# Moving ten elementwise steps per sequence from VectorE to GpSimd in a fused two-layer adapter kernel

## The chip, the cores and the metric

The kernel runs on one core of a Trainium2 chip. The metric is device time in microseconds (us) of one execution. Before the change three executions took 510.02, 510.29 and 511.91 us; the median is 510.29.

## The reference

The input `x` is 8 sequences of 256 tokens, 1024 wide, in float32. Two layers are applied, each as `x = x + ffn(cond(x))`:

```python
# layer 0
base   = x @ W0.T
logits = x @ Wr0.T + 5.0 * one_hot(lang_id)           # 8 experts
gates  = softmax over the top 2 of logits
cond   = base + 2.0 * sum_e gates[e] * (x @ A0c[e].T) @ B0[e].T     # rank 16
x      = x + top1(cond @ route_w.T) * (cond @ A0f[e].T) @ Bw[e].T   # e: the top expert
# layer 1
cond   = x @ W1.T + b1 + 2.0 * (x @ lora_As[slot]) @ lora_Bs[slot]
h      = cond @ W_base.T + b_base + 2.0 * (top 2 softmax gates over 8 experts, rank 16 adapters A1, B1)
x      = x + h
```

Inside layer 0 the output of `cond` only enters the small ffn, so its weights can be folded into small matrices. In layer 1 the two large matrices can be multiplied with each other once.

## The kernel before, in words

A prologue of some 190 us multiplies the weights together and leaves three things in SBUF: `C0` for layer 0, `Mdir` (256 columns that are multiplied directly) and `G` (the other 920 columns, arranged as seven right factors for one level of Strassen's scheme). Every matrix is kept as a high part (float32 rounded to TensorE's fast format) and a low part (the rest), and each product is three matmuls: high by high, high by low, low by high (`three`, lines 1354 to 1358). ScalarE makes a high part by a copy (line 624), VectorE the low part by a subtraction (`lo`, line 877).

After that `slot(b, ...)` runs once per sequence b on each engine: slot 0, a loop of two rounds with two slots each (slots 1 to 4), and slots 5 to 7. The instructions of each engine run in the order written, and semaphores tie the engines together. A slot does the layer-1 work of sequence b and the layer-0 work of sequence b+1, two token tiles (`a`, `a+1`) of 128 tokens each:

- TensorE: `small0` (layer-0 product of a tile; its result `p0` feeds the gates), then 44 steps of main work: 16 direct ones on `Mdir` and 28 Strassen ones on `G`. Between them stand short pieces: the transpose of `hg` (`turn_small(hg_ready, ...)`), `add_lora0`, `turn_hs`, `adapter`, `lora` in six parts, and `ffn0` in four groups, each of which needs `x1_add` of the group before it (they share the bank `x1w`).
- VectorE: `gates0` (about a dozen short instructions on 8 columns that end in `hg`), `top1`, `gates1`, sums into `ybuf` (`keep_p16`, `keep_p15`, `keep_p167`, `y_c21`, `y_c22`, `y_c12`), `x1_add` (adds the layer-0 result into `x_raw`), block transposes of newly loaded `x` (`turn_x`), and low parts.
- The left factors of Strassen's scheme come from the four 128x512 quarters of `x_raw`, A11, A12 (first half of the tile) and A21, A22 (second half): S1 = A21+A22, S2 = S1-A11, S3 = A11-A21, S4 = A12-S2. `s_sums` makes them in place (lines 1060 to 1074), ScalarE's `s_part` their high halves, VectorE's `s_part` (S1, S2) and `s_lo_part` (S3, S4) their low halves. TensorE waits for `s12_lo` before its second product and for `s34_lo` before its sixth and seventh.
- SyncE issues DMAs in its own order: `load_as`, the first half of the next `x` tile pair after `s_raw`, `load_e`, the second half after `s34_lo`, `load_f`, the two stores.
- GpSimd has only work of the prologue, among it `xT_lo_part(2, 0, ...)` (line 598) and four subtractions for `G_raw` (lines 602 to 607). It has nothing to do in the slots.

Two buffers `x_raw0` and `x_raw1` take turns.

Of the kernel before, what the change touches and what calls it, by code (L numbers as in the profile page):

```python
# [6 lines left out]
F32 = mybir.dt.float32  # L7
# [3 lines left out]
ALU = mybir.AluOpType  # L11
# [12 lines left out]
def adaln_ffn(nc, x, lang_ids, slot_ids, W0, Wr0, A0c, B0, route_w, A0f, Bw, W1, b1, lora_As, lora_Bs,  # L24
# [31 lines left out]
    with ctx:  # L56
# [335 lines left out]
        def _(sp):  # L392
# [124 lines left out]
            def slot_dmas(b, turn, last, more_x):  # L517
# [5 lines left out]
                if not last:  # L523
                    load_as(b + 1, True)
                if more_x:

                    sp.wait_ge(s_raw, b * 4 + 4)
                    load_x(b * 2 + 4, 0, x_raw[turn])
                if not last:
                    sp.wait_ge(z1_done, m + 2)  # L530
                    load_e(b + 1)
                if more_x:

                    sp.wait_ge(s34_lo, b * 2 + 2)
                    load_x(b * 2 + 5, 1, x_raw[turn])
                if not last:
# [27 lines left out]
        def _(gp):  # L564
# [27 lines left out]
            def xT_lo_part(t, half, raw):  # L592
                for h in range(2):
                    gp.wait_ge(xT_hi, t * 2 + h + 1)
                    sub(half_of(xT[1], h), raw_block(raw, half, h), half_of(xT[0], h).bitcast(F32)).then_inc(xT_lo, 1)

            gp.wait_ge(x_turned, 1)
            xT_lo_part(2, 0, x_raw[1])
# [9 lines left out]
            gp.wait_ge(m_done, 3 * K)  # L608
            gp.memset(Fbuf[:, :].bitcast(F32), 0.0).then_inc(memsets_done, 1)


        @block.scalar
        def _(act):
# [74 lines left out]
            def s_part(q, turn, nth):  # L688
                name = ("S1", "S2", "S3", "S4")[nth]
                if nth < 2:  # L690

                    wait_earlier(act, p_done, q * 7 - 1 + nth if not isinstance(q, int) or q > 0 else 0)
                elif nth == 2:
                    act.wait_ge(h1_done, q * 2 + 2)
                else:
                    act.wait_ge(p_done, q * 7 + 1)
                j = (1, 1, 0, 1)[nth]
                hi_half(s_raw, q * 4 + (1, 3, 2, 4)[nth], left_of(turn)[name][:, 0, :], raw_block(x_raw[turn], 1, j), s_hi)

# [174 lines left out]
        def _(dve):  # L874
# [174 lines left out]

            def xT_lo_part(t, half, raw):  # L1050
                for h in range(2):
                    dve.wait_ge(xT_hi, t * 2 + h + 1)
                    lo(half_of(xT[1], h), raw_block(raw, half, h), half_of(xT[0], h)).then_inc(xT_lo, 1)

            def s_lo_part(q, turn, n):
                left = left_of(turn)[("S3", "S4")[n]]
                dve.wait_ge(s_hi, q * 4 + 3 + n)
                lo(left[:, 1, :], raw_block(x_raw[turn], 1, n), left[:, 0, :]).then_inc(s34_lo, 1)

            def s_sums(q, turn, nths):  # L1060
                raw = x_raw[turn]
                A11r, A12r, A21r, A22r = (raw_block(raw, i, j) for i in range(2) for j in range(2))
                for nth in nths:
                    if nth == 0:
                        dve.wait_ge(a_lo, q * 4 + 4)
                        dve.tensor_tensor(A22r, A21r, A22r, ALU.add).then_inc(s_raw, 1)
                    elif nth == 1:
                        dve.tensor_tensor(A21r, A11r, A21r, ALU.subtract).then_inc(s_raw, 1)
                    elif nth == 2:
                        dve.wait_ge(s12_lo, q * 2 + 1)  # L1070
                        dve.tensor_tensor(A22r, A22r, A11r, ALU.subtract).then_inc(s_raw, 1)
                    else:
                        dve.wait_ge(s12_lo, q * 2 + 2)
                        dve.tensor_tensor(A22r, A12r, A22r, ALU.subtract).then_inc(s_raw, 1)

            def add_y(tile, part, bank, base, ready):
# [187 lines left out]
            for nth, which in enumerate((T1, T3, T2, T4)):  # L1264
                dve.wait_ge(g3_hi, nth + 5)
                lo_right(3, which, right_raw(3, which), g3_lo)
            s_sums(0, 0, (0, 1))
            s_part(0, 0, 0)
            s_sums(0, 0, (2,))


            def slot(b, turn, has_a, has_n):
                m, a, n, q = b * 2, b * 2 + 2, b * 2 + 4, b + 1
                raw = x_raw[1 - turn]

                if has_a:
                    gates0(a, q)
                s_part(b, turn, 1)
                s_sums(b, turn, (3,))
                hs_part(m, 0)  # L1280
                if has_a:
                    hgT_part(a)
                    xT_lo_part(a + 1, 1, raw)
                hs_part(m + 1, 1)
# [7 lines left out]
                keep_p16(b)  # L1292
                s_lo_part(b, turn, 0)
                s_lo_part(b, turn, 1)
                if has_a:
# [8 lines left out]
                if has_a:  # L1304
                    whT_part(a + 1, 1)
                if has_a:
                    x1_add(q, 0, raw)
                    x1_add(q, 1, raw)
                    x1_add(q, 2, raw)
                if has_n:  # L1310
                    xT_lo_part(n, 0, x_raw[turn])
                if has_a:
                    a_part(q, 1 - turn, 0)
                keep_p167(b)
                if has_a:
# [3 lines left out]
                    a_part(q, 1 - turn, 3)  # L1319
                if has_a:  # L1320
                    s_sums(q, 1 - turn, (0, 1))
                y_c21(b)
                y_c22(b)
                if has_a:
                    as_part(q)
                    s_part(q, 1 - turn, 0)
                    s_sums(q, 1 - turn, (2,))
                y_c12(b)
                if has_n:
                    dve.wait_ge(x_in[1], b * 64 + 64)  # L1330
                    turn_x(1, x_raw[turn])
            slot(0, 0, True, True)
# [9 lines left out]
        def _(pe):  # L1342
# [180 lines left out]
            def slot(b, turn, has_a, has_n, first=False):  # L1523
# [87 lines left out]
                pe.wait_ge(as_lo, b + 1)  # L1611
                late = 6 if first else 0
                main_to(14 + late)
                if has_a:
                    turn_small(hg_ready, a + 1, pt_hg, hg[:, :], thg_done)
                main_to(17 + late)
                if has_a:
                    add_lora0(a)
                turn_hs(m)
                main_to(19 + late)  # L1620
                adapter(m, 0)
                turn_hs(m + 1)
                main_to(21 + late)
                adapter(m + 1, 1)
                if has_a:
                    turn_small(wh_ready, a + 1, pt_wh, wh[:, :], twh_done)
                main_to(22 + late)
                if has_a:
                    small0(a + 1, main_tile)
                main_to(24 + late)  # L1630
                if has_a:
# [21 lines left out]
                if has_a:  # L1653
                    pe.wait_ge(whT_lo, a + 2)
                    pe.wait_ge(y_act, b * 3 + 1)
                    for g in range(4):
                        if g:
                            pe.wait_ge(x1_sum, q * 4 + g)
                        ffn0(q, g, x1w)
                        main_to(39 + g)  # L1660
                        if g < 2:
                            lora(m + 1, 1, g)
                if not has_a:
                    lora(m + 1, 1, 0)
                    lora(m + 1, 1, 1)
                main_to(43)
# [34 lines left out]
```

## Time and profile before

| | |
|---|---|
| median of three executions | 510.29 us |
| profiled execution | 511.91 us, its span 510.1 us |
| TensorE busy | 482.2 us (95%) |
| VectorE busy | 347.3 us (68%) |
| ScalarE busy | 154.3 us (30%) |
| GpSimd busy | 17.4 us (3%) |

The span is the time from the first to the last instruction of the profiled execution. The busy shares are of the span. A matmul's busy time contains its way through the array, so consecutive matmuls overlap and their starts tell more than their durations. In a timeline row the first number is the start and the second the duration, both in us; brackets at the end hold the idle time of the engine before the instruction and what ended it.

### The profile page before, as it was taken

To read this page: it belongs to the slowest core of one execution; us is meant where nothing else is said; L and a number is where in the kernel's file an instruction comes from. 1 tells how busy PE (TensorE), PEld (TensorE's weight loads), DVE (VectorE), ACT (ScalarE), POOL (GpSimd) and SP (SyncE) were. 2 spreads that over 40 slices of the span, in tenths; PEclk is the share of its full clock that TensorE was granted. 3 is DMA by queue.
4 is the path that set the end of the run, shared out by engine and by line. 5 is a ranking of instruction groups with operands and counts; after the bars stand their busy time and mean duration, and the time that the engine had idled before them with its cause. 6 is when DMAs were issued, how large, how long until landed. Compare 5 with 4: busy or idle time off the path is not lost.

```text
span 510.1 us, 8514 instructions
## 1 busy us (share of the span) xinstructions
PE 482.2 (95%) x2911; PEld 433.7 (85%) x2911; DVE 347.3 (68%) x997; ACT 154.3 (30%) x339; POOL 17.4 (3%) x24
## 2 busy tenths in 40 slices
PE   6999999999999999799999998999999999999795
PEld 4987898999998898688988987888988988898785
DVE  3736855484769598659859748758867876974552
ACT  4445530232313543123314223313323322322120
POOL 2040000000000500000000000000000000000000
PEclk9999999999999999899999999999999999999898
DMA  8974817211113013204113223221420520200202
GB/s 251 345 237 165 243 54 159 94 42 42 41 42 87 4 23 44 42 11 121 30 31 105 44 42 105 44 41 57 89 42 15 132 42 16 89 3 1 98 1 83
DMA packets 88277, 40.28 MB, mean 79 GB/s; under 512 B 68488, under 2 KB 82322, under 8 KB 88111
## 3 DMA queue, kind: packets, MB, share of 16 engines
q1 hardware_dynamic: 87966, 39.25, 28.9%
q0 software_dynamic: 272, 0.56, 0.5%
q8 instruction: 19, 0.31, 0.2%
q14 instruction: 20, 0.16, 0.1%
HBM read 28.64 MB, written 11.16 MB: 78 GB/s over the span
## 4 chain that ended last, share of the span: by engine, by line
PE 67%; DVE 23%; issue 4%; ACT 2%; DMA 2%; DVEq 0%; SPq 0%; ACTq 0%
PE banks L1356 19%; PE banks L1358 19%; PE banks L1357 18%; DVE left L877 5%; PE banks L1370 3%; PE banks L1351 3%; DVE ybuf L1078 3%; DVE x_raw L925 2%; DVE G L877 2%; DVE xTlo L877 1%; PE banks L1596 1%; DVE b_acc L1175 1%; DMA wraw<-in_L_cond_W_dram 1%; ACT left L624 1%; DMA fe_lo_dram<-fe_keep_lo 1%
## 5 line engine op out<-in xcount | busy, mean ns | idle before, releaser
L1356 PE MATMUL banks<-G,left 128*128 128x460 f32 x224 | 88.4, 395 | 0.3 <-DVE left L877 0.3
L1357 PE MATMUL banks<-G,left 128*128 128x460 f32 x224 | 83.5, 373 | 0.0
L1358 PE MATMUL banks<-G,left 128*128 128x460 f32 x224 | 83.3, 372 | 0.0
L1356 PE MATMUL banks<-WbThi,ws_hi 128*128 128x460 f32 (+1 forms) x216 | 75.2, 348 | 0.5 <-DVE Mdir L877 0.5
L1358 PE MATMUL banks<-WbThi,ws_lo 128*128 128x460 f32 (+1 forms) x216 | 73.3, 339 | 0.0
L1357 PE MATMUL banks<-WbTlo,ws_hi 128*128 128x460 f32 (+1 forms) x216 | 73.1, 338 | 0.0
L624 ACT ACTIVATE left<-x_raw 128x512 fp32r<-128x512 f32 x64 | 38.7, 628 | 70.8 <-DVE x_raw L1037 29.1
L1356 PEld LDWEIGHTS banks<-G,left 128*128 128x128 f32 x224 | 42.6, 190 | 5.2 <-DVE left L877 0.5
L1358 PEld LDWEIGHTS banks<-G,left 128*128 128x128 f32 x224 | 42.4, 189 | 4.6
L1357 PEld LDWEIGHTS banks<-G,left 128*128 128x128 f32 x224 | 42.6, 190 | 2.5
L1356 PEld LDWEIGHTS banks<-WbThi,ws_hi 128*128 128x128 f32 x216 | 40.6, 188 | 3.7 <-DVE ws_lo L877 0.6
L1357 PEld LDWEIGHTS banks<-WbTlo,ws_hi 128*128 128x128 f32 x216 | 40.8, 189 | 3.3
L1356 PE MATMUL banks<-Mdir,left 128*128 128x256 f32 x128 | 37.9, 296 | 5.9 <-DVE Mdir L877 5.9
L877 DVE SCALAR_TENSOR_TENSOR left<-x_raw,left 128x512 fp32r<-128x512 f32 x64 | 42.5, 684 | 1.2 <-ACT left L624 0.7
L1358 PEld LDWEIGHTS banks<-WbThi,ws_lo 128*128 128x128 f32 x216 | 40.7, 188 | 3.1
L1037 DVE TENSOR_TENSOR x_raw<-banks,x_raw 128x512 f32<-128x512 f32 x28 | 19.3, 689 | 27.1 <-PE banks L1358 27.1
L1358 PE MATMUL banks<-Mdir,left 128*128 128x256 f32 x128 | 36.7, 287 | 0.0
L1357 PE MATMUL banks<-Mdir,left 128*128 128x256 f32 x128 | 36.7, 287 | 0.0
L1078 DVE TENSOR_TENSOR ybuf<-banks,ybuf 128x460 f32<-128x460 f32 x48 | 29.5, 626 | 7.6 <-PE banks L1358 6.0
L1356 PE MATMUL banks<-C0hi,xThi 128*128 128x272 f32 x112 | 32.2, 288 | 0.2 <-DVE ws_lo L877 0.2
L1358 PE MATMUL banks<-C0hi,xTlo 128*128 128x272 f32 x112 | 32.2, 288 | 0.0
L1357 PE MATMUL banks<-C0lo,xThi 128*128 128x272 f32 x112 | 32.2, 287 | 0.0
(211 smaller groups left out, 970.4 us busy)
## 6 DMA issues: line engine op xcount, KB each, us to landing
out_dram<-ybuf SPq DMA_DIRECT2D x15, 512.0 KB, 2.7
x_raw<-in_x_dram SPq DMA_DIRECT2D x56, 128.0 KB, 3.7
x_raw<-in_L_cond_W_dram SPq DMA_DIRECT2D x10, 512.0 KB, 5.5
wraw<-in_L_cond_W_dram SPq DMA_DIRECT2D x6, 512.0 KB, 3.9
wraw<-in_L_ffn_W_base_dram SPq DMA_DIRECT2D x4, 512.0 KB, 6.2
x_raw<-in_L_ffn_W_base_dram SPq DMA_DIRECT2D x4, 512.0 KB, 6.6
xin_first<-in_x_dram SPq DMA_DIRECT2D x1, 1024.0 KB, 8.0
x1T_dram<-xin_first SPq DMA_DIRECT2D x1, 1024.0 KB, 4.0
```

The lines of the kernel that those rows point to most:

```text
L624: act.activation(dst, src, ACT.Copy).then_inc(ready, 1)
L877: return dve.scalar_tensor_tensor(out=out_, in0=src, scalar=scale, in1=hi.bitcast(F32), op0=ALU.mult, op1=ALU.subtract)
L925: dve.transpose(tile, tile).then_inc(x_turned, 1)
L1037: dve.tensor_tensor(raw_quarter(raw, g), by_half(x1w), raw_quarter(raw, g), ALU.add).then_inc(x1_sum, 1)
L1078: return dve.tensor_tensor(ybuf[tile][:, y0:y0 + n], bank, base, ALU.add).then_inc(ready, 1)
L1175: dve.scalar_tensor_tensor(out=b_acc[:, c0:c0 + w], in0=Wb_of[c][n][:, k, :].bitcast(F32), scalar=bcol[:, k:k + 1], in1=b_acc[:, c0:c0 + w ...
L1351: ins = pe.transpose(unit_bank(q)[:, col:col + width], src, ident[0:kp, 0:kp])
L1356: pe.matmul(out_, l[0], r[0], start=start, stop=False, **kw)
L1357: pe.matmul(out_, l[0], r[1], start=False, stop=False, **kw)
L1358: return pe.matmul(out_, l[1], r[0], start=False, stop=stop, **kw)
L1370: ins = pe.matmul(banks[:, k, 0:2 * RC], w, R0T[:, j, :], start=j == 0 and n == 0, stop=j == K - 1 and n == 1)
L1596: pe.matmul(y, hsT[half][:, :], Fbuf[:, s], start=False, stop=True, skip_group_check=True)\
```

## The change

The four sums of `s_sums`, the four low parts of `xT` (two calls of `xT_lo_part`) and the two of `s_lo_part` go from VectorE to GpSimd, as a new `slot` of GpSimd. With it:

- S4 is written over A12 instead of over S2, so the fourth sum no longer waits for S2's low part. The load of the first half of the next tile then waits for `s34_lo` too, and both halves are issued together.
- VectorE's `s_part(b, turn, 1)` (low part of S2) stands ahead of `gates0(a, q)`; the transpose of the second half goes from the slot's end to before the `x1_add`s.
- TensorE's short pieces come one to two steps earlier (`hg` after 12 steps instead of 14), in the first slot up to eight steps earlier (`late` is gone); the lora parts 0 and 1 of the second tile stand after 42 steps instead of between the `ffn0` groups.

```diff
--- before.py
+++ after.py
@@ SyncE, slot_dmas
                     load_as(b + 1, True)
-                if more_x:
-
-                    sp.wait_ge(s_raw, b * 4 + 4)
-                    load_x(b * 2 + 4, 0, x_raw[turn])
-                if not last:
                     sp.wait_ge(z1_done, m + 2)
                     load_e(b + 1)
                 if more_x:
 
                     sp.wait_ge(s34_lo, b * 2 + 2)
-                    load_x(b * 2 + 5, 1, x_raw[turn])
+                    for half in range(2):
+                        load_x(b * 2 + 4 + half, half, x_raw[turn])
@@ GpSimd
+            def s_sums(q, turn):
+                raw = x_raw[turn]
+                gp.wait_ge(a_lo, q * 4 + 4)
+                gp.tensor_tensor(raw_block(raw, 1, 1), raw_block(raw, 1, 0), raw_block(raw, 1, 1), ALU.add)\
+                  .then_inc(s_raw, 1)
+                gp.wait_ge(s_raw, q * 4 + 1)
+                sub(raw_block(raw, 1, 0), raw_block(raw, 0, 0), raw_block(raw, 1, 0)).then_inc(s_raw, 1)
+                gp.wait_ge(s12_lo, q * 2 + 1)
+                sub(raw_block(raw, 1, 1), raw_block(raw, 1, 1), raw_block(raw, 0, 0)).then_inc(s_raw, 1)
+                gp.wait_ge(s_raw, q * 4 + 3)
+                sub(raw_block(raw, 0, 1), raw_block(raw, 0, 1), raw_block(raw, 1, 1)).then_inc(s_raw, 1)
+
+            def s_lo_part(q, turn, n):
+                left = left_of(turn)[("S3", "S4")[n]]
+                gp.wait_ge(s_hi, q * 4 + 3 + n)
+                sub(left[:, 1, :], raw_block(x_raw[turn], 1 - n, n), left[:, 0, :].bitcast(F32)).then_inc(s34_lo, 1)
...
+            s_sums(0, 0)
+
+            def slot(b, turn, has_a, has_n):
+                a, n, q = b * 2 + 2, b * 2 + 4, b + 1
+                if has_a:
+                    xT_lo_part(a + 1, 1, x_raw[1 - turn])
+                s_lo_part(b, turn, 0)
+                s_lo_part(b, turn, 1)
+                if has_n:
+                    xT_lo_part(n, 0, x_raw[turn])
+                if has_a:
+                    s_sums(q, 1 - turn)
@@ VectorE, slot
+                s_part(b, turn, 1)
                 if has_a:
                     gates0(a, q)
-                s_part(b, turn, 1)
-                s_sums(b, turn, (3,))
                 hs_part(m, 0)
                 if has_a:
                     hgT_part(a)
-                    xT_lo_part(a + 1, 1, raw)
...
                 keep_p16(b)
-                s_lo_part(b, turn, 0)
-                s_lo_part(b, turn, 1)
...
+                if has_n:
+                    dve.wait_ge(x_in[1], b * 64 + 64)
+                    turn_x(1, x_raw[turn])
                 if has_a:
                     x1_add(q, 0, raw)
                     x1_add(q, 1, raw)
                     x1_add(q, 2, raw)
-                if has_n:
-                    xT_lo_part(n, 0, x_raw[turn])
-                if has_a:
                     a_part(q, 1 - turn, 0)
                 keep_p167(b)
...
-                if has_a:
-                    s_sums(q, 1 - turn, (0, 1))
                 y_c21(b)
                 y_c22(b)
                 if has_a:
                     as_part(q)
                     s_part(q, 1 - turn, 0)
-                    s_sums(q, 1 - turn, (2,))
                 y_c12(b)
-                if has_n:
-                    dve.wait_ge(x_in[1], b * 64 + 64)
-                    turn_x(1, x_raw[turn])
@@ TensorE, slot
-                late = 6 if first else 0
-                main_to(14 + late)
+                main_to(12)
                 if has_a:
                     turn_small(hg_ready, a + 1, pt_hg, hg[:, :], thg_done)
-                main_to(17 + late)
+                main_to(15)
                 if has_a:
                     add_lora0(a)
+                main_to(16)
                 turn_hs(m)
-                main_to(19 + late)
+                main_to(18)
                 adapter(m, 0)
                 turn_hs(m + 1)
-                main_to(21 + late)
+                main_to(20)
                 adapter(m + 1, 1)
...
-                main_to(22 + late)
+                main_to(21)
                 if has_a:
                     small0(a + 1, main_tile)
-                main_to(24 + late)
+                main_to(24)
...
                         ffn0(q, g, x1w)
                         main_to(39 + g)
-                        if g < 2:
-                            lora(m + 1, 1, g)
-                if not has_a:
-                    lora(m + 1, 1, 0)
-                    lora(m + 1, 1, 1)
+                main_to(42)
+                lora(m + 1, 1, 0)
+                lora(m + 1, 1, 1)
                 main_to(43)
```

## Rows read from the trace of the kernel before

**Rows 1.** Busy time by stretch (start:end, length, engines, clock, DMA); granted clock over 40 slices.
```profile
core 0: us, PE busy (x) PEld busy (x) DVE busy (x) ACT busy (x) POOL busy (x), PEclk, DMA share, GB/s
238.90:279.40 40.50, 39.50 (x245) 35.45 (x245) 30.53 (x102) 11.73 (x29) 0.00 (x0) 1.00 0.28 60
474.00:482.00 8.00, 7.11 (x47) 7.11 (x48) 4.43 (x10) 0.63 (x1) 0.00 (x0) 0.79 0.33 131
...
PEclk9999999999999999899999999999999999999898
```
**Rows 2.** Waits of TensorE and its weight load, 195 to 510 us: total, times, longest.
```profile
PE banks L1405 <- DVE hg L941: 5.2, 3, 3.0
...
PEld banks L1356 <- DVE hgTlo L877: 6.0, 13, 0.6
```
**Rows 3.** Instruction groups by form: busy us, mean ns of one, idle before.
```profile
L590 POOL TENSOR_TENSOR xTlo<-x_raw,xThi 128x512 fp32r<-128x512 f32 x2 | 2.5, 1288 | 125.9 <-ACT xThi L624 125.9
...
L877 DVE SCALAR_TENSOR_TENSOR left<-x_raw,left 128x512 fp32r<-128x512 f32 x64 | 42.5, 684 | 1.2 <-ACT left L624 0.7
```
**Rows 4.** Timelines of GpSimd and VectorE near 165 and 174 us; last, one tile's durations.
```profile
173.40 1.18 POOL L590 TENSOR_TENSOR G_raw<-m_raw 128x460 f32<-128x460 f32 x1
173.82 1.25 DVE L877 SCALAR_TENSOR_TENSOR G<-m_raw,G 128x460 fp32r<-128x460 f32 x1
174.54 1.57 POOL L590 TENSOR_TENSOR G_raw<-m_raw,G_raw 128x460 f32<-128x460 f32 x1
...
165.33 0.64 DVE L877 SCALAR_TENSOR_TENSOR Mdir<-asraw,Mdir 128x128 fp32r<-128x128 f32 x1
...
L877 DVE SCALAR_TENSOR_TENSOR Mdir<-asraw,Mdir x2: 280/280/281, 354.4 to 394.8; 128x128 fp32r<-128x128 f32 x2
```
**Rows 5.** Timeline where slot 2 ends and slot 3 begins, 299 to 313 us.
```profile
299.44 0.28 PE L1356 MATMUL banks<-whThi,BwThi 128*128 128x256 f32 x1
...
303.39 0.29 PE L1356 MATMUL banks<-whThi,BwThi 128*128 128x256 f32 x1
...
304.30 0.69 DVE L1037 TENSOR_TENSOR x_raw<-banks,x_raw 128x512 f32<-128x512 f32 x1 [1.47 <-PE banks L1358]
...
305.05 0.38 PE L1356 MATMUL banks<-whThi,BwThi 128*128 128x256 f32 x1 [0.15 <-DVE x_raw L1037]
...
307.39 0.19 PEld L1356 LDWEIGHTS banks<-ws_hi,wzThi 128*128 128x128 f32 x1 [0.52 <-DVE ybuf L1078]
...
308.96 0.28 PE L1356 MATMUL banks<-C0hi,xThi 128*128 128x272 f32 x1
...
312.69 0.38 PE L1356 MATMUL banks<-Mdir,left 128*128 128x256 f32 x1 [0.56 <-DVE Mdir L877]
```
**Rows 6.** Timelines of the transposes of `hg` in slot 2 and the gates of slot 3.
```profile
277.52 0.33 PE L1405 MATMUL banks<-ident,hg 128*128 128x128 f32 x1
...
291.46 0.27 PE L1405 MATMUL banks<-ident,hg 128*128 128x128 f32 x1
...
317.16 0.17 DVE L946 TENSOR_TENSOR lgc<-banks,bias 128x8 f32<-128x8 f32 x1 [1.58 <-issue]
...
317.83 1.13 ACT L624 ACTIVATE xThi<-x_raw 128x512 fp32r<-128x512 f32 x2
...
319.02 0.17 DVE L977 TENSOR_TENSOR gc<-gac,gbc 128x8 f32<-128x8 f32 x1
...
319.57 0.33 PE L1405 MATMUL banks<-ident,hg 128*128 128x128 f32 x1 [1.67 <-DVE hg L941]
```
**Rows 7.** Timeline of the first slot.
```profile
189.76 0.68 DVE L1066 TENSOR_TENSOR x_raw<-x_raw 128x512 f32<-128x512 f32 x1
...
190.37 0.28 PE L1356 MATMUL banks<-Mdir,left 128*128 128x256 f32 x1
...
209.01 0.30 PE L1405 MATMUL banks<-ident,hg 128*128 128x128 f32 x1 [3.04 <-DVE hg L941]
```
**Rows 8.** Timeline of TensorE where the last slot begins.
```profile
474.89 0.39 PE L1356 MATMUL banks<-Mdir,left 128*128 128x256 f32 x1 [2.74 <-DVE Mdir L877]
```
**Rows 9.** Timeline of SyncE's queue: the load of half a tile pair.
```profile
279.00 2.98 SPq L400 DMA_DIRECT2D x_raw<-in_x_dram  x4
```

More of the change, by code:

```diff
@@ L609, in _ @@
             gp.memset(Fbuf[:, :].bitcast(F32), 0.0).then_inc(memsets_done, 1)
+            s_sums(0, 0)
[9 more added lines that the diff above has]
+                    s_sums(q, 1 - turn)
+            slot(0, 0, True, True)
+            with gp.Fori(0, 2) as i:
+                for turn in (1, 0):
+                    slot(i * 2 + 2 - turn, turn, True, True)
+            slot(NB - 3, 1, True, True)
+            slot(NB - 2, 0, True, False)
+            slot(NB - 1, 1, False, False)
         @block.scalar
@@ L696, in s_part @@
                     act.wait_ge(p_done, q * 7 + 1)
-                j = (1, 1, 0, 1)[nth]
-                hi_half(s_raw, q * 4 + (1, 3, 2, 4)[nth], left_of(turn)[name][:, 0, :], raw_block(x_raw[turn], 1, j), s_hi)
+                i, j = ((1, 1), (1, 1), (1, 0), (0, 1))[nth]
+                hi_half(s_raw, q * 4 + (1, 3, 2, 4)[nth], left_of(turn)[name][:, 0, :], raw_block(x_raw[turn], i, j), s_hi)
             def keep_p1(b):
@@ L1048, in s_part @@
                 lo(left[:, 1, :], raw_block(x_raw[turn], 1, 1), left[:, 0, :]).then_inc(s12_lo, 1)
[L1050 to L1074, printed above, removed]
             def add_y(tile, part, bank, base, ready):
@@ L1266, in _ @@
                 lo_right(3, which, right_raw(3, which), g3_lo)
-            s_sums(0, 0, (0, 1))
             s_part(0, 0, 0)
-            s_sums(0, 0, (2,))
             def slot(b, turn, has_a, has_n):
```

## The prediction, made before the change was run

> **What bounds the kernel now.** I read four views: busy time by stretch, who waited for whom on TensorE, the timeline where a slot ends, and, for the engine that is to take over work, the instructions of GpSimd (POOL). In the loop over the eight sequences a slot repeats about every 40.4 us, TensorE is busy 39.5 us of it, VectorE 30.5 us and GpSimd not at all [rows 1]. So TensorE's list of work sets the time, and an edit is worth only what it takes from TensorE's waits or adds to them. The waits that are left all end on VectorE: three on `hg` (5.2 us) and thirteen short ones of the weight load on `hgTlo` (6.0 us) [rows 2]. In the timeline of a slot's end the reader sees four: TensorE waits before the last lora part (0.52 us at 307.39), before the first direct product (0.56 us at 312.69, for the low part of `Mdir`), before `hg` (0.2 us in a usual slot, 1.67 us at 319.57, where VectorE first lost 1.58 us at the loop's edge), and before the last `ffn0` group [rows 5, 6]. Two are outside the pattern: 3.04 us in the first slot (209.01) and 2.74 us before the last (474.89), and a granted clock of 0.79 over 8 us follows the latter [rows 7, 8, 1]; the page's clock line shows a lower digit at the former too.
>
> **What moves.** Per slot, ten operations of 128x512 leave VectorE (four sums, four low parts of `xT`, two of S3 and S4), each 0.68 us long and about 0.6 from start to start [rows 3]: 6 us less. On GpSimd the same operation takes 1.29 us [rows 3], 13 us per slot on an engine that is idle for 40. Capacity is no problem on either side. What decides is the chain that ends each slot, since three of the four sums lie in it, and whether the two engines disturb each other.
>
> They do. GpSimd's subtraction that starts at 173.40 takes 1.18 and ends at 174.58. VectorE's subtraction of two SBUF tensors starts at 173.82 and needs 1.25 us, so it ends 0.49 after GpSimd's; GpSimd's next then needs 1.57 [rows 4]. They take turns, each waiting for the other's whole instruction. A smaller one, `Mdir<-asraw,Mdir` (128x128), took 0.64 beside GpSimd where two undisturbed ones take 0.28 [rows 4]. By the Trainium skill ("SBUF — State Buffer", SBUF: two separate sides) the two engines share a port pair under an exclusive lock, which a VectorE instruction with two SBUF inputs also wants; by that rule, the rows agree, and the change is worth less than VectorE's relief suggests.
>
> **The slot's end, worked from E, the start of the fourth `ffn0` group (305.05).** TensorE today needs 3.91 us from E to `small0` at 308.96, of which 0.4 is the wait at 307.39 [rows 5]. The new order moves two lora parts (1.23 us) behind E, and `c_kept` is then long there: 3.91 - 0.4 + 1.23 = E+4.74. `small0` takes 3.03 (308.96 to 312.69 less the wait and a restart), so the direct products may start at E+7.77; twelve of them at 0.357 (14 in 312.69 to 319.57 less the wait) end at E+12.05, where TensorE now wants `hg`.
> VectorE: `x1_add` of group 3 starts 0.91 to 1.0 after its group (303.39 to 304.30) and ends at E+1.7; ScalarE's two high halves end at E+2.9; the last low part ends at E+3.7. GpSimd's first sum: E+3.8 to 5.1. ScalarE's S1 half to 5.75; the second sum holds the port to 6.35, so the low part of S1 runs 6.35 to 6.9 instead of from 5.8. Third sum 6.95 to 8.2, S2 half to 8.87, the fourth sum holds the port to 9.45, so the low part of S2 ends at about 10.05 and `gates0` starts at g = E+9.95 (0.6 start to start). The S2 part now stands ahead of the gates; that is what it costs.
> Undisturbed, `hg` reaches TensorE 2.41 after g (317.16 to 319.57) [rows 6]. But ScalarE starts `xThi` 0.67 after g, and its first half lets GpSimd's `xT` low part start at g+1.4 and hold the port to g+2.68; the gate's two-input sum, due at g+1.86 (319.02) [rows 6], waits for it. The rest of the chain takes 0.55, so `hg` is there at g+3.23 = E+13.15: TensorE waits X = 1.1 us.
> From `hg` to the next E (277.52 to 305.05, 27.53): two direct products more (+0.71), the wait for `hgTlo` gone (-0.4), and E earlier by 0.63, because the `ffn0` groups now follow each other at the 1.66 us that `x1_add` allows (303.39 to 305.05) where the first two took 3.95 [rows 5, 6]. That is a cost hidden in a gain: the loras that filled those gaps are now behind them.
> Today E to `hg` is 14.52 with the loop's edge and 12.9 without. A usual crossing thus changes by 12.05 + X - 12.9 + 0.71 - 0.4 - 0.63 = **X - 1.2**, with X = 1.1 about -0.1 us. There are five, and a sixth, out of the first slot, at about -0.4: -0.9 together. The loop's edge (1.58 us on VectorE) falls into the time in which the S2 part waits for GpSimd anyway: -1.6 once, what is late next there being the fourth sum.
>
> **First slot.** `late` goes, so TensorE stands still where it starts its thirteenth step today (190.37), instead of doing eight more steps before it wants `hg`. VectorE reaches the S1 part at 189.76, where its first sum stands [rows 7], since the two first sums were done on GpSimd before; 190.45, third sum to 191.8, fourth to 193.07, S2 part to 193.6, gates and the blocked sum 3.1: `hg` at 196.6. From there to the second `hg` a usual slot takes 13.94 (277.52 to 291.46), here -0.44 for the wait and +0.71: 210.8 against 209.01 [rows 6, 7]. **+1.8 us**, with a low clock after either wait, so that cancels.
>
> **Last slot.** No `small0` stands ahead of it. `Mdir`'s low part comes after the lora's ybuf sum (E+4.9) and waits for the first GpSimd sum: TensorE starts at E+5.35 instead of about E+6.45: -1.1, -0.3 from the stretch before, and the wait shrinks from 2.74 to about 0.6, after which I expect no low clock: 8 x 0.21 = 1.7 [rows 1, 8]. **-3.0 us.**
>
> **At no cost.** The x loads are issued at `hg`+8, behind S4's low part; four issues take 2.98 us [rows 9], so even with as long again for landing the first half is there at `hg`+14, and VectorE turns it at `hg`+15. If that cover were gone, each us late would delay VectorE's work on the second token tile. GpSimd's own loop edge has no row; between nothing and VectorE's 1.58 us I take either, because GpSimd idles 1.9 us there (E+9.45 to g+1.4). The turn of the second half falls into the 1.3 us that VectorE idles ahead of the first `x1_add`.
>
> **Sum.** +1.8 - 0.9 - 1.6 - 3.0 = -3.7 us. The profiled execution was timed at 511.91 (span 510.1), 1.6 above the median of 510.29; the same step from the median gives **506.5 us**.
>
> **Rivals.**
> (a) *The gates hardly meet GpSimd* (X = 0: short instructions slip in, or the sums start later than I think they must). For it: the gate's sum reads eight columns only. Against: the 128x128 one waited [rows 4]. Each crossing gains 1.1 more (6.6) and the first slot 1.1: 510.3 - 3.7 - 7.7 = 499.
> (b) *Slower: the gates and GpSimd's two `xT` operations take turns.* Place: between the gate's two scaled comparisons (g+1.54) and its sum. If the second comparison must also wait for the port (to g+2.68), GpSimd's second operation goes next (to g+3.97) and the gate's sum after it: `hg` at g+4.5, X = 2.4. It decides above X = 1.2 per crossing. For it: the strict turns of rows 4. Against: a comparison reads one SBUF tensor and no row shows such a one beside GpSimd. Seven times +1.3: 510.3 - 3.7 + 9.1 = 515.7, more if the clock falls after such waits. The Trainium skill ("VectorE: DVE Perf Modes", The perf-mode tier table) gives fp32 one-tensor operations in SBUF a double rate by both ports; by the lock that makes them wait too, which is this rival. No row here decides it.
> (c) *Nothing moves by what can be told*: each GpSimd hand-over costs 0.2 us more than I took; three lie in the chain, X = 1.7, and the saving at the ends is eaten: 510.
>
> **Chances.** Forecast (503.5 to 509.5) 0.5, (a) 0.2, (b) 0.2, (c) 0.1. Two runs of this kernel tell apart about 0.5%, that is 507.7 and 512.9. Of the forecast's case 0.35 lies below 507.7; faster 0.55, within 0.25, slower 0.2. Range 500 to 515.
>
> **What would show it.** In the changed profile: GpSimd at 1.3 us per operation, ten per slot; `hg` waited for by about 1 us in every slot, and its releaser VectorE; the gate's sum starting on time but lasting over 0.8 us; no wait for `Mdir` in a usual slot, and 0.6 us before the last; three gaps of 0.3 us between `ffn0` groups; a wait of some 6 us at step 12 of the first slot. If the gate's sum takes 0.17 there, (a) holds; if a comparison takes over 1 us, (b). A wait of VectorE on the x loads would prove the cover wrong.

## The result: 3.0% slower, and the profile after the change

The changed kernel takes 526.19 us (median of four, 525.72 to 526.41) against 510.77 for the one before (the three executions named at the start and a fourth of 511.26): a ratio of 1.030, 95% interval 1.028 to 1.032. The forecast was 506.5 us in 500 to 515. The profiled execution was timed at 525.70 us, its span 523.9.

TensorE's waits for `hg`, from the list of waits of the changed kernel (total us, times, longest), answer to [rows 2]; the weight load's wait for `hgTlo` is gone, as forecast.

```profile
PE banks L1399 <- DVE hg L973: 23.0, 7, 7.5
...
PEld banks L1350 <- DVE x_raw L1069: 11.5, 21, 0.6
```

`hg` went from 5.2 us in 3 waits to 23.0 in 7: one in every slot that has layer-0 work. The instruction groups (busy us, mean ns) answer to [rows 3] and show who became slow:

```profile
L586 POOL TENSOR_TENSOR xTlo<-x_raw,xThi 128x512 fp32r<-128x512 f32 x28 | 35.2, 1278 | 193.6 <-ACT xThi L656 193.6
...
L909 DVE SCALAR_TENSOR_TENSOR left<-x_raw,left 128x512 fp32r<-128x512 f32 x48 | 39.4, 835 | 18.3 <-ACT left L656 17.8
...
L1003 DVE TENSOR_SCALAR gac<-iota,ixfc,wc 128x8 f32<-128x8 f32 x16 | 11.8, 738 | 0.0
L1006 DVE TENSOR_SCALAR gbc<-iota,ixfc,wc 128x8 f32<-128x8 f32 x16 | 11.7, 731 | 0.0
...
L1009 DVE TENSOR_TENSOR gc<-gac,gbc 128x8 f32<-128x8 f32 x16 | 2.7, 168 | 0.6
```

GpSimd's operations cost what [rows 3] said. VectorE's low parts grew from 684 to 835 ns in the mean. The surprise is the two comparisons `gac` and `gbc` of eight columns each: 0.73 us in the mean of 16. The sum `gc`, which I expected to be held, takes 0.17.

The timeline of one slot's end, in which E is 269.98 (start us, duration us; brackets: idle before, and who ended it), answers to [rows 5, 6]:

```profile
269.98 0.39 PE L1350 MATMUL banks<-whThi,BwThi 128*128 128x256 f32 x1
...
273.76 1.29 POOL L596 TENSOR_TENSOR x_raw<-x_raw 128x512 f32<-128x512 f32 x1 [11.29 <-DVE left L909]
...
274.81 0.28 PE L1350 MATMUL banks<-C0hi,xThi 128*128 128x272 f32 x1
...
275.13 1.29 POOL L586 TENSOR_TENSOR x_raw<-x_raw 128x512 f32<-128x512 f32 x1
...
275.75 1.22 DVE L909 SCALAR_TENSOR_TENSOR left<-x_raw,left 128x512 fp32r<-128x512 f32 x1 [0.54 <-ACT left L656]
...
277.80 0.28 PE L1350 MATMUL banks<-Mdir,left 128*128 128x256 f32 x1
...
280.18 0.15 DVE L978 TENSOR_TENSOR lgc<-banks,bias 128x8 f32<-128x8 f32 x1
...
281.51 1.33 DVE L1003 TENSOR_SCALAR gac<-iota,ixfc,wc 128x8 f32<-128x8 f32 x1
281.54 2.50 POOL L586 TENSOR_TENSOR xTlo<-x_raw,xThi 128x512 fp32r<-128x512 f32 x2 [1.83 <-ACT xThi L656]
282.76 1.30 DVE L1006 TENSOR_SCALAR gbc<-iota,ixfc,wc 128x8 f32<-128x8 f32 x1
284.10 0.17 DVE L1009 TENSOR_TENSOR gc<-gac,gbc 128x8 f32<-128x8 f32 x1
284.63 0.29 DVE L973 TENSOR_TENSOR hg<-banks,gc 128x128 f32<-128x128 f32 x1 [0.37 <-DVE gc L1009]
...
284.98 0.33 PE L1399 MATMUL banks<-ident,hg 128*128 128x128 f32 x1 [2.79 <-DVE hg L973]
```

The reader is to see the two `xT` operations of GpSimd (281.54 to 284.04) and under each of them one comparison: the first ends with the first operation, the second with the second. When the sum's turn comes, GpSimd has nothing left. `hg` reaches TensorE at g+4.80 (g, the gates' first instruction, is 280.18), where the gates of the kernel before took 2.41 [rows 6]; in the other slots it is g+4.45 to g+4.80.

Two slots from `hg` to `hg`, then the stretch behind the first slot's wait and that behind the wait at 284.98, by windows (engines' busy time, then the granted clock), answer to [rows 1]:

```profile
core 0: us, PE busy (x) PEld busy (x) DVE busy (x) ACT busy (x) POOL busy (x), PEclk, DMA share, GB/s
...
242.57:284.98 42.41, 39.16 (x244) 35.43 (x245) 31.09 (x92) 11.68 (x29) 12.76 (x10) 1.00 0.34 58
284.98:328.38 43.40, 40.48 (x244) 36.98 (x245) 29.50 (x92) 11.69 (x29) 12.80 (x10) 0.96 0.31 56
198.03:206.00 7.97, 7.96 (x36) 7.52 (x37) 3.20 (x17) 1.56 (x6) 1.29 (x1) 0.64 0.00 0
...
285.00:290.00 5.00, 5.00 (x26) 4.82 (x26) 1.77 (x10) 1.07 (x3) 1.13 (x1) 0.66 0.00 2
```

A slot takes 42.4 us instead of 40.4, and about 43.5 where the granted clock falls behind the wait: 0.66 over 285 to 290, a mixture of the two levels (1.0 is 2.4 GHz, 0.5 is 1.2).

### The profile page after: what moved, and what is told of

The parts are those of the page before. It is cut to its first block, busy times and chain, and to the rows that moved or that the text cites. A ratio compares the mean times of both kernels' runs of the same rounds, so it can differ in the third digit from the quotient of the medians.

```text
span 523.9 us, 8531 instructions
## 1 busy us (share of the span) xinstructions
PE 483.9 (92%) x2911; PEld 438.3 (84%) x2911; DVE 341.3 (65%) x923; ACT 154.1 (29%) x339; POOL 112.0 (21%) x98
## 4 chain that ended last, share of the span: by engine, by line
PE 48%; issue 24%; DVE 13%; POOL 8%; ACT 3%; DMA 2%; SPq 0%; POOLq 0%; DVEq 0%; ACTq 0%
PE banks L1350 13%; PE banks L1352 13%; PE banks L1351 13%; PE banks L1364 3%; PE banks L1345 3%; POOL x_raw L586 3%; DVE left L909 2%; POOL xTlo L586 2%; POOL left L586 2%; DVE G L909 2%; POOL x_raw L596 1%; ACT left L656 1%; DVE gbc L1006 1%; DVE b_acc L1181 1%; DVE x_raw L1069 1%
## 5 line engine op out<-in xcount | busy, mean ns | idle before, releaser
L1350 PE MATMUL banks<-G,left 128*128 128x460 f32 x224 | 89.9, 401 | 0.0
L1351 PE MATMUL banks<-G,left 128*128 128x460 f32 x224 | 84.5, 377 | 0.0
L1352 PE MATMUL banks<-G,left 128*128 128x460 f32 x224 | 83.8, 374 | 0.0
L586 POOL TENSOR_TENSOR xTlo<-x_raw,xThi 128x512 fp32r<-128x512 f32 x28 | 35.2, 1278 | 193.6 <-ACT xThi L656 193.6
L909 DVE SCALAR_TENSOR_TENSOR left<-x_raw,left 128x512 fp32r<-128x512 f32 x48 | 39.4, 835 | 18.3 <-ACT left L656 17.8
L1350 PEld LDWEIGHTS banks<-G,left 128*128 128x128 f32 x224 | 43.4, 194 | 5.1 <-DVE wzTlo L909 0.2
L1352 PEld LDWEIGHTS banks<-G,left 128*128 128x128 f32 x224 | 43.1, 192 | 4.8
L1351 PEld LDWEIGHTS banks<-G,left 128*128 128x128 f32 x224 | 43.4, 194 | 2.6
L586 POOL TENSOR_TENSOR x_raw<-x_raw 128x512 f32<-128x512 f32 x24 | 31.0, 1290 | 9.4 <-DVE left L909 8.2
L586 POOL TENSOR_TENSOR left<-x_raw,left 128x512 fp32r<-128x512 f32 x16 | 20.7, 1294 | 54.4 <-ACT left L656 54.4
```

The costliest lines, as they stand in the source:

```text
L586: return gp.tensor_tensor(out_, a, b, ALU.subtract)
L909: return dve.scalar_tensor_tensor(out=out_, in0=src, scalar=scale, in1=hi.bitcast(F32), op0=ALU.mult, op1=ALU.subtract)
L1350: pe.matmul(out_, l[0], r[0], start=start, stop=False, **kw)
L1351: pe.matmul(out_, l[0], r[1], start=False, stop=False, **kw)
L1352: return pe.matmul(out_, l[1], r[0], start=False, stop=stop, **kw)
```

## Experiments

Medians of four to eight executions; a ratio is to the kernel before on the same chip, with its 95% interval. A usual slot is neither the first nor the one behind the loop's edge: there b1, f1, f2 and f4 wait for `hg` 2.3, 1.5, 1.7 and 1.0 us. The lines shown come from one profiled execution of each kernel; that of a2 was its fastest (526.1), as was that of b1 (515.8), and that of f4 its slowest (497.3).

| kernel | us | ratio | wait for `hg` in a usual slot |
|---|---|---|---|
| changed | 526.2 | 1.030 [1.028, 1.032] | 2.5 to 2.8 |
| e1_hold_xT | 506.7 | 0.990 [0.986, 0.994] | 0.4 to 0.7 |
| e3_xT_back | 506.3 | 0.989 [0.986, 0.992] | 0.4 to 0.5 |
| a2_old_order | 531.6 | 1.038 [1.034, 1.043] | 3.0 to 3.4 |
| b1_pe_order | 518.7 | 1.013 [1.009, 1.017] | 0.6 to 0.7 |
| e5_sums_late | 507.8 | 0.990 [0.988, 0.993] | none, but `wh` |
| e6_sums_late_first | 507.6 | 0.992 [0.990, 0.995] | none, but `wh` |
| f1_s3_first | 504.7 | 0.985 [0.980, 0.989] | up to 0.3 |
| f2_s3_old_order | 505.4 | 0.986 [0.983, 0.990] | 0.4 to 0.9 |
| f4_s4_late | 495.8 | 0.968 [0.964, 0.971] | none |
| f5_s4_late_new_order | 500.2 | 0.978 [0.974, 0.981] | none |

Theory 1 is that VectorE's gates are held by GpSimd's `xT` operations. Theory 2 is that TensorE's new order costs the time.

**e1_hold_xT: one wait more.** GpSimd holds the first `xT` low part until `hg` is made.

```diff
                 if has_a:
+                    gp.wait_ge(hg_ready, a + 1)
                     xT_lo_part(a + 1, 1, x_raw[1 - turn])
```

> The changed kernel with one wait more: GpSimd starts the two low parts of xT for tile a+1 only once VectorE has finished hg of tile a (hg_ready). Theory 1, the port: the 2.5 us that TensorE waits for hg per slot come from the gate's two comparisons, each held for a whole GpSimd operation (1.3 us). Then gates0 takes 2.4 us again from its first instruction to hg instead of 4.8, the wait for hg falls to 0.2 to 0.5 us in a usual slot and from 7.5 to about 5.2 in the first, and the time to 506 to 510 us (7 x 2.35 off 526.2, and up to 4 more if the low clock in three slots goes with it). Theory 2, the order: the wait comes from hg being wanted after 12 steps instead of 14 with the low part of S2 ahead of the gates, whatever GpSimd does at that moment. Then the wait stays above 2 us per slot and the time above 521.

506.71 us, as theory 1 expected: one wait on an idle engine is worth about 20 us (4.0% between the ratios). The same two comparisons and a gate in this kernel's groups and timeline:

```profile
L1004 DVE TENSOR_SCALAR gac<-iota,ixfc,wc 128x8 f32<-128x8 f32 x16 | 4.6, 286 | 0.0
L1007 DVE TENSOR_SCALAR gbc<-iota,ixfc,wc 128x8 f32<-128x8 f32 x16 | 4.6, 286 | 0.0
```
```profile
278.10 0.33 PE L1400 MATMUL banks<-ident,hg 128*128 128x128 f32 x1 [0.74 <-DVE hg L974]
278.21 2.55 POOL L586 TENSOR_TENSOR xTlo<-x_raw,xThi 128x512 fp32r<-128x512 f32 x2 [3.33 <-DVE hg L974]
```

They are back at 0.29 us, and GpSimd's pair starts 0.11 behind `hg`'s transpose. What cost the time is that the gates and GpSimd's `xT` meet; theory 1 stands.

**e3_xT_back: the same by another way.** The second tile's `xT` low part is VectorE's again, after `hgT_part`; GpSimd keeps the other eight operations.

```diff
@@ GpSimd, slot
-                if has_a:
-                    xT_lo_part(a + 1, 1, x_raw[1 - turn])
@@ VectorE, slot, after hgT_part(a)
+                    for h in range(2):
+                        dve.wait_ge(xT_hi, (a + 1) * 2 + h + 1)
+                        lo(half_of(xT[1], h), raw_block(raw, 1, h), half_of(xT[0], h)).then_inc(xT_lo, 1)
```

> The changed kernel with one thing undone: the low part of xT of the second tile (two operations per slot) is VectorE's again, after hgT. GpSimd keeps the sums, S3, S4 and the first tile's xT. Nothing of GpSimd then runs beside the gates, as in e1_hold_xT, but by another way. Theory 1: hg wait 0.3 to 0.7 in a usual slot, comparisons of the gate back to 0.2 us, 507 us (505 to 510). Theory 2 (the lost time comes from the sums and the order, not from the meeting of the gates with xT): 520 or more.

506.25 us, inside theory 1's range, comparisons 0.285 us. So it is not the extra wait of e1 that helps: two edits that share only that nothing of GpSimd runs beside the gates give the same time.

**p1_port: which forms of VectorE are held.** A kernel of its own: each form three times alone, then three times beside a steady row of GpSimd's 128x512 subtractions. It computes nothing of the reference.

> A kernel of its own (it computes nothing of the reference and copies a tile out): fifteen forms of VectorE instructions, three times each, first alone and then while GpSimd subtracts 128x512 tiles one after another. Theory 1: a comparison or a copy of a few columns from SBUF to SBUF, and every instruction with two SBUF tensors, takes up to 1.3 us longer beside GpSimd, whatever its size; instructions that read PSUM once, and MAX8, keep their length. Theory 2 has the comparisons at their 0.28 us beside GpSimd too.

Its timeline: two copies of the set-up, then the forms alone (from 6.42) and beside GpSimd (from 24.75):

```profile
4.61 0.43 DVE L70 COPY db<-big 128x512 f32<-128x512 f32 x1
5.07 0.69 DVE L71 COPY bank<-big 128x512 f32<-128x512 f32 x1
...
6.42 0.95 DVE L78 TENSOR_SCALAR ts<-io,v 128x8 f32<-128x8 f32 x3
7.40 0.53 DVE L80 TENSOR_SCALAR ts<-v 128x1 f32<-128x1 f32 x3
7.96 0.57 DVE L82 TENSOR_TENSOR tt<-io,v 128x8 f32<-128x8 f32 x3
8.57 0.57 DVE L84 TENSOR_TENSOR tp<-bank,v 128x8 f32<-128x8 f32 x3
...
9.77 0.58 DVE L88 MAX8 mx<-io 128x8 f32<-128x8 f32 x3
...
17.34 3.81 DVE L103 STREAM_TRANSPOSE tr<-big 128x1024 f32<-128x1024 f32 x3
...
24.75 2.66 DVE L78 TENSOR_SCALAR ts<-io,v 128x8 f32<-128x8 f32 x3
27.44 0.53 DVE L80 TENSOR_SCALAR ts<-v 128x1 f32<-128x1 f32 x3
28.00 3.06 DVE L82 TENSOR_TENSOR tt<-io,v 128x8 f32<-128x8 f32 x3
31.10 0.57 DVE L84 TENSOR_TENSOR tp<-bank,v 128x8 f32<-128x8 f32 x3
31.70 0.57 DVE L86 COPY cpp<-bank 128x8 f32<-128x8 f32 x3
32.30 0.58 DVE L88 MAX8 mx<-io 128x8 f32<-128x8 f32 x3
...
48.11 3.81 DVE L103 STREAM_TRANSPOSE tr<-big 128x1024 f32<-128x1024 f32 x3
```

The comparison's form goes from 0.95 to 2.66 for three (the first of them started 0.11 us before GpSimd did), the sum of two SBUF tensors from 0.57 to 3.06. A scalar form on one column (an addition, not the gate's comparison), MAX8, the transpose, and the three forms that read PSUM (`bank`) don't change at all. The row that rival (b) lacked is the first pair.

**b1_pe_order and a2_old_order: TensorE's order by itself.** The kernel before with only the changed order of TensorE's short pieces, and the changed kernel with only the old one.

```diff
@@ b1: before.py, TensorE, slot (a2: the changed kernel, the same lines the other way)
-                main_to(14 + late)
+                main_to(12)
...
-                        if g < 2:
-                            lora(m + 1, 1, g)
+                main_to(42)
+                lora(m + 1, 1, 0)
+                lora(m + 1, 1, 1)
```

> The kernel before with TensorE's new order alone; VectorE still does all ten operations and GpSimd none. Theory 1, the port: the order costs little by itself: hg is wanted 0.7 us earlier and the ffn0 groups wait for x1_add three times instead of once, while the wait for Mdir's low part goes; 511 to 515 us, hg waited for by about 0.9 us in a usual slot. Theory 2, the order: most of the 15 us is here, time above 518.

> The changed kernel with TensorE's old order (hg after 14 steps, late = 6 in the first slot, lora parts between the ffn0 groups). Theory 1: the gates still meet GpSimd in every slot, so hg comes 4.7 to 4.8 us after the gates' first instruction and TensorE waits for it by about 3 us per usual slot; only the first slot gets its 5 us back; 518 to 523 us. Theory 2: within 1% of the kernel before.

b1 took 518.70 us: over the 511 to 515 of theory 1, and over theory 2's 518 too. But the kernel before read 512.15 on that chip, so the order by itself costs 6.5 us (1.3%) where nothing of GpSimd is in the way, and not most of the 15. a2 took 531.61, slower than the changed kernel and outside both expectations. Its `hg` waits:

```profile
PE banks L1399 <- DVE hg L973: 25.6, 8, 3.7
```

With the old order TensorE wants `hg` earlier after E (the two loras don't stand between), so it waits 3.0 to 3.4 us instead of 2.5 to 2.8, and its clock is lower (0.954 to 0.969 over its runs, 0.968 to 0.975 in the changed kernel). So the order isn't what made the change slow: with the old one back the kernel is slower still, and most of what b1 paid can't be seen while `hg` is late. That the wait hides it is argued from these waits, not measured by itself.

**e5_sums_late and e6_sums_late_first: the sums out of the gates' way.** From e1, S1 and S2 are made first and GpSimd does S3 and S4 only after `hg`; e6 also restores `late` in the first slot.

```diff
@@ e5, GpSimd, slot
+                    gp.wait_ge(hg_ready, a + 1)
+                s_sum3(b, turn)
+                if has_a:
                     xT_lo_part(a + 1, 1, x_raw[1 - turn])
+                s_sum4(b, turn)
@@ e6, TensorE, slot
-                main_to(12)
+                late = 6 if first else 0
+                main_to(12 + late)
...
```

> As e1_hold_xT, and the sums on GpSimd in the order S1, S2 and then, only after hg of the next slot, S3 and S4, so that neither the low part of S1 nor that of S2 waits for a GpSimd operation that nobody needs yet. Theory 1: each of the two saves about 0.5 to 0.6 us in the chain, gates0 starts at E+9.1 to 9.2 instead of E+10.2 (E: start of the fourth ffn0 group), hg is never waited for in a usual slot, first slot about 4.2 us; 502 to 506 us. Theory 2: no difference to e1_hold_xT beyond 1 us.

> As e5_sums_late, and in the first slot the short pieces of TensorE stand six steps later again (late = 6, as in the kernel before). Both theories: TensorE works in the first slot where it waited at the thirteenth step; the wait of about 4 us there falls to under 2, but one for the second hg (3.0 us before) can come back. 499 to 503 us by theory 1.

Both missed: 507.77 and 507.62, no better than e1. In e5's list the wait has moved; its timeline shows the crossing at the loop's edge, and then `top1`'s comparison in the slot before:

```profile
PE banks L1408 <- DVE wh L982: 4.4, 6, 1.4
```
```profile
320.19 2.53 POOL L586 TENSOR_TENSOR xTlo<-x_raw,xThi 128x512 fp32r<-128x512 f32 x2
322.68 1.29 POOL L586 TENSOR_TENSOR x_raw<-x_raw 128x512 f32<-128x512 f32 x1
...
324.38 0.33 PE L1408 MATMUL banks<-ident,wh 128*128 128x128 f32 x1 [0.52 <-DVE wh L982]
```
```profile
282.60 1.21 DVE L1048 TENSOR_SCALAR gt<-iota,ixft,mxt 128x8 f32<-128x8 f32 x1
```

GpSimd's row of work now lies on `top1`, whose cast and comparison make `wh`: the comparison takes 1.21 us there and 0.29 in e1. In e6 the first slot's wait came back for the second `hg` (3.0 us).

**f1_s3_first and f2_s3_old_order: another order of the sums.** On top of e1, S3 = A11-A21 over A11 needs only two quarters and goes first; S1, S2 and S4 are made over A21, A22 and A12; the low parts of S3 and S4 wait for `wh`. f2 has the old order of TensorE too.

```diff
@@ GpSimd, s_sums
+                gp.wait_ge(a_lo, q * 4 + (3 if first else 2))
+                sub(raw_block(raw, 0, 0), raw_block(raw, 0, 0), raw_block(raw, 1, 0)).then_inc(s_raw, 1)
                 gp.wait_ge(a_lo, q * 4 + 4)
-                gp.tensor_tensor(raw_block(raw, 1, 1), raw_block(raw, 1, 0), raw_block(raw, 1, 1), ALU.add)\
+                gp.tensor_tensor(raw_block(raw, 1, 0), raw_block(raw, 1, 0), raw_block(raw, 1, 1), ALU.add)\
...
@@ GpSimd, slot
+                    gp.wait_ge(wh_ready, a + 1)
                 s_lo_part(b, turn, 0)
```

> As e1_hold_xT, with the sums rewritten so that S2 no longer waits for the low part of S1 (S3 = A11 - A21 over A11 first, then S1 = A21 + A22 over A21, S2 = A22 - S3 over A22, S4 = A12 - S2 over A12), and the low parts of S3 and S4 held until wh is ready, so that top1 meets no GpSimd operation either. By theory 1 and the turns seen in p1_port: the gates start as soon as small0 has ended (about E+8.3), hg is waited for in no usual slot, wh neither, about 39.5 us per slot; hg of the first slot at 193.5 instead of 196.1; 498 to 503 us. If the chain's end were not what holds the gates, the time stays at 506 to 507.

> As f1_s3_first with TensorE's old order. The gates are early enough for hg at 14 steps either way, so the two ffn0 gaps are filled by the lora parts again: 0.6 to 0.7 us per slot off f1, about 38.8 us per slot, and the first slot's wait for the first hg gone, that for the second (3 us) back; 495 to 500 us.

504.73 and 505.40: 2.0 and 1.3 us less than e1, whose interval overlaps theirs, and short of both expectations. The timeline of f2 says why (E = 303.73):

```profile
305.35 3.21 DVE L911 SCALAR_TENSOR_TENSOR left<-x_raw,left 128x512 fp32r<-128x512 f32 x3
306.11 1.29 POOL L586 TENSOR_TENSOR x_raw<-x_raw 128x512 f32<-128x512 f32 x1 [10.25 <-DVE left L911]
```

The early sum falls between three low parts, which take 3.21 us for the 2.08 they took in the changed kernel, so in a usual slot the gates start at E+9.75: 0.45 us earlier than in the changed kernel, and not at E+8.3.

**f4_s4_late and f5_s4_late_new_order: VectorE's order fitted to it.** From f2, two low parts come one `x1_add` earlier, `Mdir`'s goes ahead of `y_c21`, and GpSimd's fourth sum waits for `wh`. How much each of the three is worth was not measured. f5 is f4 with the new order of TensorE.

```diff
@@ GpSimd, slot
                     gp.wait_ge(wh_ready, a + 1)
+                s_sum4(b, turn)
                 s_lo_part(b, turn, 0)
@@ VectorE, slot
                     x1_add(q, 1, raw)
-                    x1_add(q, 2, raw)
                     a_part(q, 1 - turn, 0)
+                    x1_add(q, 2, raw)
+                    a_part(q, 1 - turn, 1)
                 keep_p167(b)
                 if has_a:
                     x1_add(q, 3, raw)
-                    a_part(q, 1 - turn, 1)
                     a_part(q, 1 - turn, 2)
                     a_part(q, 1 - turn, 3)
+                    as_part(q)
                 y_c21(b)
                 y_c22(b)
                 if has_a:
-                    as_part(q)
                     s_part(q, 1 - turn, 0)
```

> On top of f2_s3_old_order: GpSimd's fourth sum is held until the experts' weights (wh) of the second tile are ready, and VectorE does the low parts of A11 and A21 one x1_add earlier, and the low part of A12's high half ahead of y_c21. In f2 the gates of the next slot started at E+9.75 and the three low parts took 3.21 us for 2.08. Theory 1 (every SBUF-to-SBUF instruction that meets GpSimd is held for a whole 1.3 us, and that is where the time goes): two of the holds go, gates start about E+9.0, hg waits 0.2 or less in a usual slot, 38.8 us per slot against 39.4, 500 us median (498 to 503). Theory 2 (the list of TensorE bounds the slot at 39.4 already, and what is left of the hg waits is hidden): no change to f2, 505 us within 1.5.

> f4_s4_late with the changed kernel's order of TensorE (hg wanted after 12 steps, no late in the first slot). By theory 1 the order's own price is what the kernel before with only this order paid, up to 1.3 per cent where hg is late; here hg comes earlier, so in the usual slots the two orders should be level and only the first slot (2 to 3 us wait for hg instead of about 1) tells: f4 plus 0 to 3 us, 500 to 503. If the order costs by itself (low clock after the three gaps between the ffn0 groups), the span is f4's plus 5 or more.

f4 takes 495.75 us, 3.2% less than the kernel before and better than expected. Its gate, and then one slot by windows:

```profile
350.41 0.15 DVE L984 TENSOR_TENSOR lgc<-banks,bias 128x8 f32<-128x8 f32 x1
...
351.74 0.29 DVE L1009 TENSOR_SCALAR gac<-iota,ixfc,wc 128x8 f32<-128x8 f32 x1
```
```profile
345.86:384.34 38.48, 38.33 (x245) 35.52 (x244) 28.84 (x92) 11.80 (x29) 12.78 (x10) 1.00 0.35 62
```

The gates start at E+8.07 (E = 342.34) instead of E+9.75 in f2, and TensorE is busy 38.33 of 38.48 us: in a usual slot there is nothing left to take from its waits. f5 took 500.19 us, 4.4 more, with no `hg` wait in a usual slot either. The lists of waits of f4 and of f5 show what it pays:

```profile
PEld banks L1356 <- DVE x_raw L1075: 3.8, 7, 0.5
```
```profile
PEld banks L1356 <- DVE x_raw L1075: 13.3, 21, 0.8
```

In the new order three `ffn0` groups per slot wait for `x1_add` instead of one, since the loras that filled the gaps are gone: 39.47 us per slot for 38.48. The clock is no part of it (0.993 in f5's profiled execution, 0.982 in f4's). By the expectation's two cases, 0 to 3 and over 5, the 4.4 lies between, and the absolute 500 to 503 was met only because f4 itself came out 4 us lower than the 500 it was added to. The order has a price of its own, not hidden by an earlier `hg`.

## Why the prediction was wrong, step by step

**The step that failed** is the choice under "The slot's end": that of the gates only the two-input sum waits for GpSimd, X = 1.1 us. Measured: each of the two comparisons waits for one whole `xT` operation, the sum for none, `hg` at g+4.45 to g+4.80 instead of g+3.23, X = 2.45 to 2.79. That is rival (b) in its place and price (g+4.5, X = 2.4), though not in its detail: its first comparison slipped in and the sum was held second; in the trace the two comparisons were held and the sum was free, so that the price came out right is partly luck. The rival's 515.7 us is still 10 short of the time; the rest is below. I gave it 0.2 because no row showed a one-tensor instruction beside GpSimd. The row of the sum's 128x128 neighbour spoke of two tensors [rows 4], and from that I took "two tensors" for the condition.

What the probe puts in its place: a 128x512 copy takes 0.43 us within SBUF and 0.69 into PSUM, so the former runs at a higher rate; the copy (512 columns), the scalar form (8) and the cast (2) within SBUF were held, and so were the forms of two SBUF tensors, down to one column. The Trainium skill ("VectorE: DVE Perf Modes", The perf-mode tier table, and Why PSUM operands drop a tier) gives one-tensor fp32 forms in SBUF a double rate that uses both read ports, and rules it out with an operand in PSUM. The probe's rows agree with both: 0.43 against 0.69 us for the copy, and the copy out of PSUM keeps its 0.57 us for three beside GpSimd. Why the one-column scalar form is free is left open.

**What that cost.** Sums made with starts of `hg`'s transposes, changed kernel minus the kernel before:

- To the second `hg` (214.87 against 209.01): +5.9, forecast +1.8. The gates started at 193.59, as worked out; both comparisons were held (1.31 and 1.30), so the first `hg` came at 198.03 instead of 196.6. The rest, 2.6, followed the wait of 7.51: the granted clock was 0.64 over the next 8 us. Here a second term failed: I had "a low clock after either wait, so that cancels" and put it at nothing. The one behind the changed kernel's wait costs 8 times 0.36, 2.9 us; that of the kernel before stands behind 209.01 (0.79 over 8 us, 1.7 us) and so in the next stretch.
- From there to the last `hg` (472.05 against 454.79, so 257.18 against 245.78): +11.4, forecast -2.5. By terms: six waits of 15.5 us in all for 6.6, +8.9; three of the six were followed by a low clock, +1.35 each (`hg` to `hg` 15.8 for 14.4 us), +4.0; the `ffn0` groups followed each other at 1.66, 1.76 and 1.75 us and not at 1.66 throughout, and with other small steps +0.36 per crossing, +2.2. These make 15.1. The kernel before paid its 1.7 us of low clock behind 209.01 in this stretch and the changed kernel paid none behind 214.87 (1.00): 13.4 of a difference of 13.9. The last 0.5 I can't place.
- From there to the end: -3.5, forecast -3.0.

Sum 5.9 + 11.4 - 3.5 = 13.8, the difference of the spans; forecast was -3.7. Of the 17.5 between them, some 10.3 are X (six times and the first slot), 5 the low clocks and 2.2 the slower pace.

**What was right.** That the engines take turns, whole instruction by whole instruction; that the gates would meet `xT` and not the sums; the two low parts blocked by the sums (1.22 and 1.23 here, 1.25 in [rows 4]). The chain from E: `small0` at E+4.83 (4.74), direct products at E+7.82 (7.77), `hg` wanted at E+12.21 (12.05; the row's 5.21 us for 14 products are 0.372 each and not the 0.357 I used, and twelve of them would have given E+12.2), gates at E+10.20 (9.95). The loop's edge cost TensorE nothing that shows in the `hg` waits. The x loads never made VectorE wait. The last slot, from the timeline of the changed kernel, starts at E+5.33 (E = 485.02; forecast E+5.35) after the short wait, and without a low clock, which answers to [rows 8]:

```profile
490.35 0.38 PE L1350 MATMUL banks<-Mdir,left 128*128 128x256 f32 x1 [0.35 <-DVE Mdir L909]
```

**A term I named and priced too low** is the loras that leave the gaps: behind E they stood at +1.23, against which I set the `ffn0` pace (-0.63): 0.6 us per slot, which I called a cost hidden in a gain. f5 against f4 shows the new order at 1.0 us per slot where `hg` doesn't wait, b1 at 1.3% in the old kernel.

**Open.** Why the clock fell behind three of the six waits: two of them were of 2.45 us and one of 2.79, while 2.50, 2.52 and 2.77 had none behind them, so their length doesn't tell; in a2 one of 3.35 had none behind it either.

## What to carry to other kernels

Before moving work to GpSimd, list what VectorE does on its critical chain at that time: every fp32 instruction there that reads only SBUF and either takes two tensors or is a copy, cast or scalar form of more than one column cost about a whole GpSimd instruction here when they met. Then hold GpSimd's work, by a wait that costs nothing on an idle engine, until that chain has passed; here it turned +3.0% into -1.0%, and with the orders of the sums and of VectorE fitted to it, -3.2%. Watch the next chain too: work pushed out of one gate fell onto the next.

## What the hardware showed that was not expected

- Held beside GpSimd (three in a row, alone to beside): TENSOR_SCALAR 128x8 0.95 to 2.66 us; two SBUF tensors 128x1 0.55 to 3.02; cast of 128x2 0.58 to 3.43; copy 128x512 1.35 to 4.28; low-part form 128x512 2.14 to 5.05. Size hardly matters: three cost 1.7 to 2.9 us more, 128x1 and 128x512 alike, beside GpSimd instructions of 1.3 us each.
- Not held at all: one-column scalar form (0.53), reciprocal of one column (0.56), MAX8 and FIND_INDEX8, memset (0.48 each), STREAM_TRANSPOSE (3.81), and the three forms tested with an input in PSUM (0.57, 0.57 and 2.14).
- GpSimd's instructions here each read two SBUF tensors. One that only writes held nothing in the single case there is: in the kernel before, GpSimd's memset runs from 182.87 to 183.82, and VectorE's low part of two SBUF tensors that starts under it at 183.31 takes its usual 0.68 us.
- By these rows the transposes of `x` could stand anywhere beside GpSimd, and a gate whose table of indices lay in PSUM might not be held; that was not tried.
